# DLRM tower: an eleventh table by one-hot products for half of the batch, dense columns loaded already turned, and a new order of the end

**Profiler page.** How to read it: one execution, slowest core, us unless ns; L and a number is a source line. 1 busy time by engine, 2 the same in 40 slices (tenths; PEclk the granted TensorE clock), 3 DMA queues, 4 the chain that set the end, 5 groups by cost and what they waited for, 6 DMA issues and landing times.

```text
span 112.0 us, 3577 instructions
## 1 busy us (share of the span) xinstructions
PE 104.5 (93%) x1531; PEld 85.0 (76%) x1531; DVE 52.0 (46%) x125; ACT 52.6 (47%) x85; POOL 65.3 (58%) x68
## 2 busy tenths in 40 slices
PE   4899999999999999989999799999998599999990
PEld 1276767668777687978899699997997498884980
DVE  5799693988989969950211220202041002320020
ACT  3537999999999999950301214300032401010110
POOL 0777777777777777777777777777777100000000
PEclk9999999999999999999999999999999958999999
DMA  3889997387899993122243543322353100132000
GB/s 60 258 239 236 246 227 224 79 233 165 212 286 218 271 225 102 47 56 57 69 122 97 130 102 89 81 60 67 92 126 82 47 6 6 41 76 40 0 0 1
DMA packets 10773, 13.37 MB, mean 119 GB/s; under 512 B 6291, under 2 KB 7955, under 8 KB 10758
## 3 DMA queue, kind: packets, MB, share of 16 engines
q1 hardware_dynamic: 8544, 8.85, 31.0%
q0 software_dynamic: 2048, 4.20, 15.0%
q10 hardware_dynamic: 166, 0.11, 0.6%
HBM read 12.22 MB, written 0.92 MB: 117 GB/s over the span
## 4 chain that ended last, share of the span: by engine, by line
PE 70%; ACT 11%; DMA 9%; issue 3%; SPq 2%; DVE 2%; ACTq 0%; DVEq 0%
PE gram L417 16%; PE ring L339 16%; PE h_ps L445 11%; PE h_ps L339 8%; PE h_ps L464 5%; DMA table<-tbl 5%; ACT distance L504 3%; PE ring L396 3%; PE h_ps L396 3%; PE ring L440 3%; PE h_ps L433 3%; ACT table_hi L518 3%; ACT cols L543 2%; DMA z_dram<-z 2%; DMA zt<-z_dram 2%
## 5 line engine op out<-in xcount | busy, mean ns | idle before, releaser
L309 POOL DMA_INDIRECT emb<-tbl,ids_sb x64 | 65.1, 1018 | 21.8 <-issue 19.2
L593 DVE TENSOR_SCALAR onehot<-ids_near 125x512 fp32r<-125x512 f32 x64 | 23.9, 431 | 5.1 <-ACT ids_near L493 5.1
L339 PE MATMUL ring<-onehot,table_hi 125*128 125x512 f32 (+1 forms) x64 | 19.6, 396 | 0.1
L417 PE MATMUL gram<-cols 128*27 128x28 f32 x1024 | 18.4, 237 | 1.0 <-ACT cols L543 0.8
L417 PEld LDWEIGHTS gram<-cols 128*27 128x27 f32 x1024 | 16.3, 146 | 3.1 <-ACT cols L543 1.2
L339 PE MATMUL ring<-onehot,table_lo 125*128 125x512 f32 (+1 forms) x64 | 17.8, 368 | 0.0
L620 DVE COPY z<-gram 128x224 f32<-128x224 f32 x8 | 3.1, 392 | 30.4 <-PE gram L417 30.4
L543 ACT ACTIVATE cols<-ring 128x512 f32<-128x512 f32 (+3 forms) x19 | 9.2, 500 | 15.9 <-PE ring L396 13.0
L445 PE MATMUL h_ps<-zt,w1z_sb 126*128 126x128 f32 (+1 forms) x96 | 14.0, 293 | 0.5 <-DMA zt<-z_dram 0.5
L339 PEld LDWEIGHTS ring<-onehot,table_hi 125*128 125x128 f32 x64 | 11.6, 196 | 3.3 <-ACT onehot L510 0.8
L580 DVE TENSOR_TENSOR table_lo<-table,table_hi 125x512 fp32r<-125x512 f32 (+1 forms) x20 | 13.9, 694 | 0.0
(11 more groups left out here) (42 smaller groups left out, 83.0 us busy)
## 6 DMA issues: line engine op xcount, KB each, us to landing
table<-tbl SPq DMA_DIRECT2D x8, 448.0 KB
emb<-tbl,ids_sb POOLq DMA_INDIRECT x64, 5.1
z_dram<-z SPq DMA_DIRECT2D x8, 112.0 KB, 1.9
w1z_sb<-w1z SPq DMA_DIRECT2D x1, 756.0 KB
zt<-z_dram SPq DMA_DIRECT2D x8, 94.5 KB
table<-tbl SPq DMA_DIRECT2D x1, 560.0 KB
w_sb<-w SPq DMA_DIRECT2D x1, 512.0 KB
table<-tbl SPq DMA_DIRECT2D x2, 224.0 KB
```

The lines of the kernel that those rows point to most:

```text
L309: nc.gpsimd.indirect_dma_start(emb[:, t, n, :], None, tables[f], bass.IndirectOffsetOnAxis(ap=ids_sb[:, t, f:f + 1], axis=0),).then_inc(s_ ...
L339: last = nc.tensor.matmul(o, part[:, j % 2, row, :], onehot[:, (2 * j + half) % OHB, row - rows[0], some_ids], start=(row == 0 and part is ...
L417: last = nc.tensor.matmul(gram[half][32 * q:32 * q + NF, NC * g:NC * (g + 1)], cols[:, 0:NF, at], cols[:, :, at], start=True, stop=True, t ...
L593: last = nc.vector.tensor_scalar(onehot[:, h % OHB, c, :], ids_near[:, j % TB, :], float(row), None, ALU.is_equal)
```

**Old kernel.**

- time, median of 3 runs: 114.35 us (114.02 to 114.51)
- time of the profiled execution: 113.84 us
- its span in the profile: 112.0 us
- busy: TensorE, its weight loads, VectorE, ScalarE, GpSimd: 104.5, 85.0, 52.0, 52.6, 65.3 us
- chain that ended last: TensorE 70%, ScalarE 11%, DMA 9%
- granted TensorE clock, 88 to 94 us (1.00 in the stretches beside it): 0.72
- HBM read: 12.22 MB
- TensorE's longest waits after the start: ScalarE's copies into `cols`, 0.8, 0.8 and 0.6 us in total; `zt` 0.5 us

**Task.**

```python
# 512 samples, 26 ids each; tables: 9 of 1,000 rows, 8 of 1,250, 8 of 12,500, 1 of 125,000; D = 128, f32
e = stack([tbl_f[ids[:, f]] for f in range(26)], axis=1)            # 512 x 26 x 128
combined = concatenate([dense[:, None, :], e], axis=1)              # 512 x 27 x 128
interactions = einsum('bfd,bgd->bfg', combined, combined)
z = interactions[:, iu, ju]                                         # 351 pairs, upper triangle
h = concatenate([z, dense], axis=1)                                 # 512 x 479
h = maximum(h @ W_top1 + b_top1, 0)                                 # 479 x 512
h = maximum(h @ W_top2 + b_top2, 0)                                 # 512 x 256
y = h @ W_top3                                                      # 256 x 1
```

**Patch.** One more table of 1,250 rows goes by one-hot products, but for tiles 2 and 3 alone, so GpSimd makes 62 gathers instead of 64; the groups become (4, 4, 4, 4) for tiles 0 and 1 and (4, 4, 4, 2, 1) for tiles 2 and 3. Ids and the selection matrix are brought to fp32r on the chip instead of fp16. The dense features are handed over feature-major and loaded twice, straight into the two places of `cols`. The schedule of the steps changes, and the filler ahead of the last MLP goes from 14 products to 6.

```diff
-N_ONEHOT = 10
-SPLIT = N_ONEHOT - 2
+N_FULL = 10
+N_LATE = 1
+N_ONEHOT = N_FULL + N_LATE
+SPLIT = N_FULL - 2
...
-SIZES = (4, 4, 4, 3, 1)
+SIZES = [(4, 4, 4, 4), (4, 4, 4, 4), (4, 4, 4, 2, 1), (4, 4, 4, 2, 1)]
...
-WARM_END = 14
+WARM_END = 6
...
-    onehot onehot dense onehot group onehot group onehot group onehot group group onehot onehot
+    onehot onehot onehot group onehot group onehot group onehot group onehot onehot
     group group front back group front
-    gram gram gram back gram gram group group gram back gram gram back
-    gram gram gram gram group mlpd gram gram gram gram group
-    mlpz mlpz group mlpz mlpz mlp2 mlp2 mlp2 mlp2 group group mlpd mlp3
+    gram gram gram back gram gram group gram back gram back gram
+    gram gram gram gram group mlpd gram back gram gram back gram group
+    mlpz mlpz mlpz mlpz mlp2 mlp2 mlp2 mlp2 group mlpd mlp3 group group
     gram gram gram mlpz gram gram mlpz gram mlpz gram gram mlpz group mlp2 mlp2 mlp2 mlp2 mlp3 mlpd group
-    group mlpz group group
-    gram gram gram mlpz gram gram mlpz gram gram mlpz gram
+    mlpz group mlpz group group
+    gram gram gram mlpz gram gram mlpz gram gram gram
     mlp2 mlp2 mlp2 mlp2 mlp3 mlpd
     mlpz mlpz mlpz mlpz mlp2 mlp2 mlp2 mlp2 mlp3
...
+        def samples(j):
+            return BACK if j >= N_FULL else slice(0, TILES * P)
+
+        def reuse(engine, j):
+            if j >= N_FULL:
+                engine.wait_ge(s_back, j - 2 - SPLIT + 1)
+            elif j >= 2:
+                engine.wait_ge(s_ohused, 2 * (j - 1))
...
-            sp.dma_start(dense_sb[:], dense.rearrange("(p t) d -> p t d", t=TILES)).then_inc(s_dense, 16)
+            for c in (0, NF):
+                sp.dma_start(cols[:, c, 0:TILES * P], dense).then_inc(s_dense, 16)
...
-                nc.tensor.matmul(id_ps[j % 2][0:TR, :], pick_sb[:, j, :], ids_f16[:], start=True, stop=True
+                nc.tensor.matmul(id_ps[j % 2][0:TR, samples(j)], pick_r[:, j, :], ids_r[:, samples(j)], start=True, stop=True
...
-                if s[0] == "dense":
-                    claim()
-                    pe.wait_ge(s_const, 16)
-                    pe.wait_ge(s_dense, 16)
-                    for t in range(TILES):
-                        last = nc.tensor.transpose(bank_of(n)[:, t * P:(t + 1) * P], dense_sb[:, t, :], ident)
-                    last.then_inc(s_full, 1)
-                    n += 1
...
+            act.wait_ge(s_pick, 16)
+            nc.scalar.activation(pick_r[:, 0:2, :], pick_sb[:, 0:2, :], ACT.Copy).then_inc(s_picked, 1)
...
             first_hi(1)
+            nc.scalar.activation(pick_r[:, 2:, :], pick_sb[:, 2:, :], ACT.Copy).then_inc(s_picked, 1)
...
-                        if moves[n][0] == "dense":
-                            nc.scalar.activation(cols[:, NF, 0:TILES * P], column_in(n), ACT.Copy)
                         nc.scalar.activation(column_out(n), column_in(n), ACT.Copy).then_inc(s_act, 1)
+                    if s[0] == "back" and s[2] == 1 and N_FULL <= s[1] + 2 < N_ONEHOT:
+                        ids_down(s[1] + 2)
+                        part_hi(s[1] + 2)
+                        share(s[1] + 2)
...
+                elif s[0] == "back" and s[2] == 1 and N_FULL <= s[1] + 2 < N_ONEHOT:
+                    prepare(s[1] + 2)
...
-        given("dense", inputs["r_dense_features"]),
+        given("dense", np.asarray(inputs["r_dense_features"]).reshape(P, TILES, D).transpose(2, 1, 0).reshape(D, TILES * P)),
```

More of the change, by code:

```diff
@@ L36, with group @@
         1250, 1000, 1000, 12500, 12500, 1250, 1250, 12500, 1250, 1000, 1000, 1250]
-N_ONEHOT = 10
-SPLIT = N_ONEHOT - 2
+N_FULL = 10
+N_LATE = 1
+N_ONEHOT = N_FULL + N_LATE
+SPLIT = N_FULL - 2
 ONEHOT = sorted(range(len(ROWS)), key=lambda f: ROWS[f])[:N_ONEHOT]
-GATHERED = [f for f in range(len(ROWS)) if f not in ONEHOT]
-ORDER = [0] + [1 + f for f in ONEHOT + GATHERED]
-SIZES = (4, 4, 4, 3, 1)
-FROM = [sum(SIZES[:g]) for g in range(len(SIZES))]
-GROUPS = [GATHERED[a:a + k] for a, k in zip(FROM, SIZES)]
+GATHERED = ONEHOT[N_FULL:] + [f for f in range(len(ROWS)) if f not in ONEHOT]
+ORDER = [0] + [1 + f for f in ONEHOT[:N_FULL] + GATHERED]
+SIZES = [(4, 4, 4, 4), (4, 4, 4, 4), (4, 4, 4, 2, 1), (4, 4, 4, 2, 1)]
+def group(t, g):
+    a = (0 if t < TILES // 2 else N_LATE) + sum(SIZES[t][:g])
+    return range(a, a + SIZES[t][g])
 KMAX = max(ROWS[f] for f in ONEHOT) // TR
@@ L89, in build @@
 def build(nc, dense, ids, ids_rows, tables, consts, pick, w1z, w1d, b1, w2, b2, w3, z_dram, out):
-    f32, f32r, i32, f16 = mybir.dt.float32, mybir.dt.float32r, mybir.dt.int32, mybir.dt.float16
+    f32, f32r, i32 = mybir.dt.float32, mybir.dt.float32r, mybir.dt.int32
     ALU, ACT = mybir.AluOpType, mybir.ActivationFunctionType
+    every_group = [(t, g) for t in range(TILES) for g in range(len(SIZES[t]))]
     counts = {}
@@ L98, in build @@
         n = counts[kind] = counts.get(kind, -1) + 1
-        of = {"dense": (), "group": divmod(n, len(GROUPS)), "gram": divmod(n, SUBS), "front": (SPLIT + n,),
+        of = {"group": every_group[n] if kind == "group" else (), "gram": divmod(n, SUBS), "front": (SPLIT + n,),
               "back": (SPLIT + n // 2, n % 2), "mlpz": divmod(n, N1), "mlp2": divmod(n, 4)}
@@ L103, in build @@
     moves = [s[:2] if s[0] == "back" else s for s in steps
-             if s[0] in ("dense", "onehot", "front", "group") or s[0] == "back" and s[2] == 0]
+             if s[0] in ("onehot", "front", "group") or s[0] == "back" and s[2] == 0]
     def moved(s):
@@ L110, in before @@
     def before(s):
-        return [moved(x) for x in steps[:steps.index(s)] if x[0] in ("dense", "onehot", "front", "group", "back")]
+        return [moved(x) for x in steps[:steps.index(s)] if x[0] in ("onehot", "front", "group", "back")]
     evictions = [moved(s) for s in steps if s in moves or s[0] == "back" and s[2] == 1]
@@ L125, in build @@
         const_sb = sb("const_sb", [P, C_END])
-        dense_sb = sb("dense_sb", [P, TILES, D])
         emb = sb("emb", [P, TILES, len(GATHERED), D])
         cols = sb("cols", [D, NC, COLS])
-        ids_row = sb("ids_row", [N_ONEHOT, TILES * P], i32)
+        ids_row = sb("ids_row", [IDK, TILES * P], i32)
         ids_near = sb("ids_near", [TR, TB, TILES * P])
-        ids_f16 = sb("ids_f16", [IDK, TILES * P], f16)
-        pick_sb = sb("pick_sb", [IDK, N_ONEHOT, TR], f16)
+        ids_r = sb("ids_r", [IDK, TILES * P], f32r)
+        pick_r = sb("pick_r", [IDK, N_ONEHOT, TR], f32r)
         table = sb("table", [TR, TB, KMAX, D])
@@ L139, in build @@
         zt = sb("zt", [P, 2, HALVES, QUADS, ZC, GH])
+        pick_sb = cols[0:IDK, SPLIT - 2:SPLIT + 1, :].rearrange("p c s -> p (c s)")[:, 0:N_ONEHOT * TR].rearrange("p (j r) -> p j r", r=TR)
         w1z_sb = sb("w1z_sb", [P, ZC, H1])
@@ L161, in build @@
         s_ids, s_const, s_dense, s_w1, s_w2 = map(sem, ("s_ids", "s_const", "s_dense", "s_w1", "s_w2"))
-        s_gather = [[sem(f"s_gather{t}_{g}") for g in range(len(GROUPS))] for t in range(TILES)]
+        s_gather = [[sem(f"s_gather{t}_{g}") for g in range(len(SIZES[t]))] for t in range(TILES)]
         s_table = [sem(f"s_table{i}") for i in range(TB)]
-        s_idrow, s_pick, s_idone, s_id16, s_idb = map(sem, ("s_idrow", "s_pick", "s_idone", "s_id16", "s_idb"))
+        s_idrow, s_pick, s_picked, s_ids_r, s_idb = map(sem, ("s_idrow", "s_pick", "s_picked", "s_ids_r", "s_idb"))
         s_near_ids = sem("s_near_ids")
@@ L203, in complete @@
         def complete(t):
-            return [m for m, s in enumerate(moves) if s[0] in ("dense", "onehot", "front")
+            return [m for m, s in enumerate(moves) if s[0] in ("onehot", "front")
                     or s[0] == "back" and t >= TILES // 2 or s[0] == "group" and s[1] == t]
@@ L213, in filled @@
                 return (s_front if moves[n][0] == "front" else s_back), moves[n][1] - SPLIT + 1
-            return s_full, len([m for m in moves[:n + 1] if m[0] in ("dense", "group")])
+            return s_full, len([m for m in moves[:n + 1] if m[0] == "group"])
         def ktiles(j):
             return ROWS[ONEHOT[j]] // TR
+        def samples(j):
[5 more added lines that the diff above has]
+                engine.wait_ge(s_ohused, 2 * (j - 1))
         def half_rows(j, half):
@@ L237, in column_out @@
             if s[0] == "group":
-                at = 1 + N_ONEHOT + FROM[s[2]]
-                return cols[:, at:at + len(GROUPS[s[2]]), s[1] * P:(s[1] + 1) * P]
+                at = 1 + N_FULL + group(*s[1:]).start
+                return cols[:, at:at + SIZES[s[1]][s[2]], s[1] * P:(s[1] + 1) * P]
             if s[0] in ("front", "back"):
                 return cols[:, 1 + s[1], FRONT] if s[0] == "front" else cols[:, 1 + s[1], BACK]
-            return cols[:, 0 if s[0] == "dense" else 1 + s[1], 0:TILES * P]
+            return cols[:, 1 + s[1], 0:TILES * P]
         def column_in(n):
@@ L246, in column_in @@
             if s[0] == "group":
-                k = len(GROUPS[s[2]])
```

(60 more changed lines are left out.)

**Estimate beforehand.** The prediction took the chain of waits to run through ScalarE up to about 22 us, then almost wholly TensorE to 81 us. Its terms, -0.9 + 2.8 - 1.4 - 1.7 = -1.2 us, gave 113.2 us, range 111.8 to 114.7.

**After the run.** Slower: a run takes 2.0% more time than it did.

| | before | changed |
|---|---|---|
| median of four runs | 114.19 us (114.02 to 114.51) | 116.45 us (115.83 to 119.32) |
| ratio to the kernel before | | 1.020, 95% interval 1.0152 to 1.0248 |
| profiled execution, its span | 113.84, 112.0 us | 115.83, 114.0 us |

The changed kernel is slower by 2%, where 1% faster was forecast.

A forecast was written before the change was run, and what follows sets the result against it.

The forecast's parts named there:

- The start comes 0.9 us earlier, since ScalarE no longer copies the dense columns: Start, up to about 22 us: two ScalarE copies, about 0.5 us each in the chain, disappear; TensorE enters its stretch 0.9 us earlier.
- the dense transposes: Start: they were said to stand where TensorE has slack, so removing them gives nothing more.
- may eat a little: Start: doubling the dense load delays the third table by about 1 us and may take a little of the gain.
- The eleventh table adds 2.8 us before the third tile's grams end: Middle: 20 more products in 2.77 us, with extra spread of ids and two transposes less, +2.8 us on the path.
- From there to the last gram 1.4 us come back: After the third tile's products: MLP piece moved ahead, 1.0 us of group waits gone, zt wait grown; -1.4 us.
- the piece that took 1.65 us: One of the MLP pieces, 1.65 instead of 0.94 us; returns to normal if TensorE does not pause before the third tile's MLP.
- The end saves 1.7 us with 8 fillers less: End: last zt load lands at 102.4 us, 14 fillers held TensorE until 104.1; eight fewer give -1.7 us.
- The reason named for a slower outcome: Pause before third tile's MLP over 1 us, clock drops there and after the filler, ScalarE delays evictions; about 115.3 us.

**Why the prediction was wrong.**

**The main cause: TensorE ran out of instructions, 2.0 us that no term had.** The forecast was 1% faster (113.2 us); measured were 2% more than the kernel before (116.45 us, ratio 1.020). The forecast's sum priced the eleventh table, and about rightly; it had no term for how TensorE gets its instructions. They come in blocks of 256, and the eleventh table's 20 products, the removed dense steps and the new order moved the ends of these blocks to places that TensorE reaches before the next block has been read in, three of the four amid short gram products. The profile of the changed kernel has four such pauses, 0.80, 0.24, 0.27 and 0.69 us, where the kernel before has one of 0.16. They stand ahead of recorded instructions 705, 1217, 2753 and 3009, each with remainder 193 modulo 256, and end 1.42 to 1.48 us after a 16 KB read.

That they cost time was shown by moving the block ends among the steps. With 48 useless small products in a stretch where TensorE waits for the ids in any case, the pauses were gone and the changed kernel took 114.80 us (ratio to the kernel before 0.990, 0.983 to 0.997). With 84 of them two pauses of 1.24 and 0.61 us came back at other steps and it took 117.20 us (ratio 1.020, 1.015 to 1.025). The intervals don't meet, though single runs do (112.60 to 117.17 us with 48, 115.85 to 118.14 with 84), and of the 3.7 us between the two profiles 1.2 is a later start of the grams. That the change without its pauses gains 1%, as the forecast had it, is weakly held: the ratio rests on two of the six runs, and the median of all six, 114.80 us, is 0.6% above that of the kernel before beside it, 114.14 us.

**A second step failed by as much: the start, 1.9 us off.** The chain of the changed kernel ended 2.6 us later than before where the sum had 1.2 us earlier. Of these 3.8 us the start makes 1.9, the pauses 1.8 and the end 0.8; smaller differences give 0.8 back.

Point by point, with the steps of the forecast:

- **"The start comes 0.9 us earlier, since ScalarE no longer copies the dense columns": wrong by 1.9 us, and in its mechanism.** The copies went, but TensorE was 1.0 us later behind the eighth one-hot table. The forecast took ScalarE for what held TensorE up to 22 us. The trace of the kernel before shows TensorE idle for 0.08 us in all between the first ids and its wait at the start of the grams, at 22.12 us, so ScalarE's time was worth next to nothing; and the dense transposes didn't stand in slack: removing them gave back no more than the ids' longer spreads (0.42 in place of 0.35 us each on the chain) took. What did count were the first ids, ready 0.60 us later (their product began at 4.25 in place of 3.65 us, as their load landed later), and a wait of 0.43 us on TensorE at 18.19 us, behind ScalarE's wait of 0.87 us for the third table, begun at 14.70 us where the kernel before began it at 13.37 us. In the run with the eleventh table gathered again that second wait was absent, TensorE took 39.35 us from the first ids to the same milestone (39.38 before), and the start was still 0.54 us late. The forecast had named the doubled dense load as something that "may eat a little". With the dense loads moved behind the sixth table the third began at 14.61 us and nothing was gained (ratio 1.027, 1.017 to 1.037), so that load wasn't shown to be the cause. Why the ids and the third table land later stays open; the third table's start moved between 13.3 and 15.7 us in the profiles of the changed kernel and its variants.
- **"The eleventh table adds 2.8 us before the third tile's grams end": right in size.** Its two halves took 1.38 + 1.39 us and its spread 0.31. From the first gram of all to the third tile's last the changed kernel needed 2.88 us more (33.36 for 30.48). The pauses of 0.80 and 0.24 us are in that; the wait of 0.78 us for ScalarE's copy before the dense part of the first MLP, which is gone, makes up for most of them. With the table gathered again, 1.9 us of pauses left on its chain, the kernel took 114.19 us, ratio 0.996.
- **"From there to the last gram 1.4 us come back": 0.74 did.** The clock dip went and the piece that took 1.65 us takes 0.94, as forecast. The two pauses of 0.27 and 0.69 us in the last tile's grams took 0.96 us of it back.
- **"The end saves 1.7 us with 8 fillers less": 0.9.** The last MLP's products of z began 1.14 us nearer to the last gram (5.69 for 6.83 us), as it now waits for `zt`, whose load took 3.02 us, not the 2.40 taken from another tile. Behind that wait its products took 2.94 us instead of 2.68 at a granted clock of 1.00, the 2.4 GHz level.
- **The reason named for a slower outcome** (a longer wait before the third tile's MLP, a lower clock there and at the end) didn't happen in the changed kernel: the clock was 1.00 throughout its profile. The outcome fell on the side of that sentence for a reason that it didn't have. The longer wait did come once the pauses were gone: 1.73 us for `zt` in the profile with 48 useless products where TensorE waits for the ids, 0.52 in the kernel before.

The table's products, too, cost their time, and with the pauses left in, taking the table out returned 2.4%; but that cost stood in the forecast, and the pauses' didn't. Its worth without pauses is only loosely known: 1.6 us by medians, 0.3% by ratios of runs with and without it, since then the last gathers set the start of the last tile's grams.

**What to carry to other kernels.**

When a kernel has thousands of tiny products on the engine that sets its time, look for idle time named "issue" in the midst of them, count the instructions between such pauses, and look at the reads of the instruction queue. If they are 256 apart, the price of a change depends on how many instructions it puts ahead of each dense stretch. Then compare a change only with the block ends moved as well, by a few instructions put where the engine waits; two counts are needed to know, since one may gain by chance.

And before an engine's saved time is credited to the end, look at the idle time of the engine that it feeds. The chain ran through ScalarE up to 22 us, but TensorE was idle for it for 0.08 us only, and of the 0.9 us that were forecast from it nothing came.

**What the runs showed of the hardware.**

- TensorE resumed 1.2 to 1.6 us after a 16 KB instruction read had landed, in each of the pauses at a block's end, in six kernels; in all ten profiles no block was entered sooner than 1.20 us after its read had ended. The reads themselves took 0.9 to 1.7 us.
- Where such a pause can stand is fixed by the count of instructions; its length, and whether it comes, are not: ahead of instruction 3009 the same kernel paused 0.69 us in one profile and 1.00 in another, ahead of 705 it was 0.80 and 0.68, and ahead of 1217, where it paused 0.24 and 0.52, the same instructions with the dense columns loaded later ran through.
- How short a block may be isn't one number. In the kernel before the block from instruction 961 to 1217 lasted 3.14 us with no pause; its successor's read had begun 0.44 us into it and taken 0.92 us. In the changed kernel the block from 2497 to 2753 lasted 3.27 us, its pause of 0.27 included; there the read began 0.83 us into it and took 1.00. A long block doesn't help if its read is late: the one from 449 to 705 in the changed kernel lasted 6.80 us with a pause of 0.80, its successor's read having begun 4.25 us into it. What delays the start of a read was not found.
- The store of 112 KB of z took 1.66 us at one place and 3.81 us at another in these profiles; within the changed kernel's the reload behind the store issued at 63.64 us could be issued only at 67.73 us. What waits for `zt` waits for it too.
